# h's turned blocks through memory in four transfers, and a new order for h, h1, the splits and the first banks

## The diff under test

The turned blocks go out to four tensors in memory, in one transfer each, and from there by features into their places, in one transfer each. ScalarE's sums for the next pair may overwrite the blocks once they are out. In the first pair the sums, h and the turning are put between the copies of the product of W_V and W_O. In the repeated pairs the order of the copies of the grams, of h and of h1 is changed on ScalarE, and on VectorE the turning alternates with h1's remainders, and each of v's last remainders goes ahead of two of h's. In the start other banks are used, h is turned earlier, the second form's mirrored part is made inside the first pair, and eight warming matmuls stand where seven stood. The names of the new semaphores and one wait in the last pair are left out below.

```diff
         PLACES += [("out_ready", j) for j in range(4)]
-        Y_SPARE = {("yl_lo", 3): (gram[1][1], ("hT_lo", DC, 0, DC)),
+        Y_SPARE = {("yl_lo", 3): (gram[1][1], ("y_lin", GP, -1, GP)),
                    ("yg_lo", 3): (gram[1][1], ("yl_lo", DC, 0, DC))}
...
         x_next, blocks = x_in
+        spilled = [nc.dram_tensor(f"spilled{a}", [P, DC, P], F32).ap() for a in range(C)]
         turned_blocks = blocks[:].rearrange("p c d -> p (c d)").rearrange("p (b c j) -> p b c j", c=C, j=Q)
...
         turned_bank = [ring[0][:], ring[1][:], ring[2][:], flat(rows)]
-        low_banks = [(ring[0][:], ring[1][:]), (ring[2][:], flat(rows))]
+        low_banks = [(ring[0][:], ring[1][:]), (GRAMS[0], GRAMS[2])]
+        first_turned = [ring[2][:], flat(rows), ring[0][:], ring[1][:]]
         def low_place(kind, j):
...
             return low_banks[kind][1][:, (j - 1) * P:(2 * j - 1) * P]
-        WARM = 7
+        WARM = 8
         LAST = PAIRS - 1
...
                 after(sp, "turned", C, p - 1, C)
+                for a in range(C):
+                    after(sp, f"moved_{a}", 16, p - 2, 16)
+                    sp.dma_start(spilled[a].rearrange("(q i) m n -> i m q n", i=Q),
+                                 turned_blocks[a * Q:(a + 1) * Q].rearrange("p (m q) c j -> p m q (c j)", q=C)
+                                 ).then_inc(S[f"spilled_{a}"], 16)
                 after(sp, "mm_q", C, p - 1, C)
                 for a in range(C):
-                    for b in range(C):
-                        sp.dma_start(f(hT_of[par][1])[b * Q:(b + 1) * Q, :, a * P:(a + 1) * P],
-                                     turned_blocks[a * Q:(a + 1) * Q, b::C].rearrange("p m c j -> p m (c j)")
-                                     ).then_inc(S[f"moved_{a}"], 16)
+                    after(sp, f"spilled_{a}", 16, p - 1, 16)
+                    sp.dma_start(f(hT_of[par][1])[:, :, a * P:(a + 1) * P], spilled[a]).then_inc(S[f"moved_{a}"], 16)
             by_rows = lambda w: w.rearrange("(c r) e -> r c e", r=P)
...
                 pe.wait_ge(S[f"a_{KIND[kind]}_hi"], DC)
-                pe.wait_ge(S["wn_g_lo"], 4 if kind == G else 2)
+                if kind == G:
+                    pe.wait_ge(S["a_g_lo"], 3)
+                else:
+                    pe.wait_ge(S["wn_g_lo"], 2)
                 for j in range(1, DC):
...
                         after(pe, "hT_hi", DC, p, DC)
+                    if kind == L and isinstance(p, int) and p == 0:
+                        pe.wait_ge(S["hT_lo"], (3, 4, 4, 4)[j])
+                        if j == 3:
+                            pe.wait_ge(S["a_g_lo"], DC)
                     a_hi, a_lo = a_form[kind]
...
                     after(pe, "k_ready", GP, q, b + 1)
-                    after(pe, "hT_lo", DC, q + 1, DC)
+                    after(pe, "y_lin", GP, q, GP)
                     for m in range(NC):
...
                     project_y(p, par, L, (0, 1))
-                    pe.wait_ge(S["a_g_low"], DC - 1)
+                    form_low(G)
                     project_y(p, par, L, (2, 3))
...
                     pe.wait_ge(S["a_g_lo"], DC)
+                    pe.wait_ge(S["a_g_low"], DC - 1)
                     pe.wait_ge(S["a_g_twice"], DC - 1)
...
                     convolve_last(j, passes)
-            pe.wait_ge(S["c_ident"], 2)
             pe.wait_ge(S["c_ones"], 3)
...
                 pe.matmul(turned_bank[3], ones_r[:], ones_r[:, 0:1].to_broadcast([P, D]), start=True, stop=True)
+            pe.wait_ge(S["c_ident"], 2)
             for j in range(DC):
...
             form_rows(L, 2)
+            form_rows(L, 3)
             turn_weights(G, 2)
             turn_weights(G, 3)
-            form_rows(L, 3)
             form_rows(G, 0)
...
             form_rows(G, 2)
+            pe.wait_ge(S["h_ready"], C)
+            for j in range(DC):
+                if j < 2:
+                    pe.wait_ge(S["wn_g_lo"], j + 3)
+                else:
+                    pe.wait_ge(S["a_l_low"], DC - 1)
+                for c in range(C):
+                    mm = pe.transpose(first_turned[j][:, c * P:(c + 1) * P], h[:, c, j * P:(j + 1) * P], ident[:])
+                mm.then_inc(S["mm_t"], 1)
             form_rows(G, 3)
-            for j in range(DC):
-                pe.wait_ge(S["h_ready"], C)
-                pe.wait_ge(S["a_g_lo"], j + 1)
-                for c in range(C):
-                    mm = pe.transpose(GRAMS[j][:, c * P:(c + 1) * P], h[:, c, j * P:(j + 1) * P], ident[:])
-                mm.then_inc(S["mm_t"], 1)
-            form_low(G)
             pe.wait_ge(S["c_ones"], 3)
...
                     rows_a = slice(a * P, (a + 1) * P)
-                    after(act, f"moved_{a}", 16 * C, p - 1, 16 * C)
+                    after(act, f"moved_{a}", 16, p - 1, 16)
                     act.activation(hT_of[par][0][:, :, rows_a], f(hT_of[par][1])[:, :, rows_a], ACT.Copy,
...
                     after(act, f"ld_x_{a}", 16, p, 16)
-                    after(act, f"moved_{a}", 16 * C, p - 2, 16 * C)
+                    after(act, f"spilled_{a}", 16, p - 2, 16)
                 for c in range(C):
                     act.activation(blocks[:, c, :], x_next[:, c, :], ACT.Copy, accum_out=sum_x[:, c:c + 1]).then_inc(S["x_summed"], 1)
+            def sum_deviations(p):
                 after(act, "x_mean", 1, p - 1, 1)
...
             turned_weights_hi(L)
-            turned_weights_hi(G)
+            turned_weights_hi(G, (0, 1))
             form_hi(L, range(DC))
+            turned_weights_hi(G, (2, 3))
+            raw_hi(wv_s, raw_v, "ld_wv", "c_wv_hi", (0, 1))
             normalise_h(0)
-            raw_hi(wv_s, raw_v, "ld_wv", "c_wv_hi", (0, 1))
             form_low(L)
+            halve_first(lambda j: first_turned[j])
             raw_hi(wv_s, raw_v, "ld_wv", "c_wv_hi", (2, 3))
             form_hi(G, range(DC))
-            halve_first(lambda j: GRAMS[j])
-            form_low(G)
             def first_pair():
...
                     raw_hi(wo_s, raw_o, "ld_wo", "c_wo_hi", (j,))
+                    if j == 1:
+                        form_low(G)
                 split_y(0, 0, G, range(DC))
...
                 act.activation(scal[:, SIGMA:SIGMA + 1], scal[:, LSIG:LSIG + 1], ACT.Exp).then_inc(S["c_exp"], 1)
+                act.wait_ge(S["c_wv_lo"], DC)
+                sum_x_next(1)
                 for j in range(DC):
+                    if j == 1:
+                        sum_deviations(1)
+                    if j == 3:
+                        normalise_h(1)
                     act.wait_ge(S["mm_wvo"], j + 1)
...
                     act.activation(w_vo[2][:, j, :], ring_bank("x1_ready", j), ACT.Copy, scale=0.5).then_inc(S["c_vo_half"], 1)
-                act.wait_ge(S["c_wv_lo"], DC)
-                sum_x_next(1)
                 copy_q(0, range(C))
-                normalise_h(1)
             def kernel_and_y(p, par):
...
                     sum_x_next(p + 1)
+                    sum_deviations(p + 1)
                     copy_q(p, (0,))
                     normalise_h(p + 1, (0, 1))
+                    normalise_h1(p - 1, (0,))
                     copy_q(p, (1,))
-                    normalise_h(p + 1, (2, 3))
-                    normalise_h1(p - 1, (0,))
+                    normalise_h(p + 1, (2,))
+                    normalise_h1(p - 1, (1,))
+                    normalise_h(p + 1, (3,))
                     copy_q(p, (2,))
-                    normalise_h1(p - 1, (1, 2))
+                    normalise_h1(p - 1, (2, 3))
                     copy_q(p, (3,))
-                    normalise_h1(p - 1, (3,))
                 split_hi(p, "mm_v", "v_lo", v[0], "v_hi", (0,))
...
                 split_hi(p, "mm_v", "v_lo", v[0], "v_hi", (2,))
-                halve(p + 1, 1 - par, (2, 3))
+                halve(p + 1, 1 - par, (2,))
                 split_hi(p, "mm_v", "v_lo", v[0], "v_hi", (3,))
+                halve(p + 1, 1 - par, (3,))
             def last_pair():
...
                                              in1=f(hT_of[par][1])[:, :, rows_a], op0=ALU.mult, op1=ALU.add).then_inc(S["hT_lo"], 1)
-            def turn_blocks(p):
-                for c in range(C):
+            def turn_blocks(p, cs=range(C)):
+                for c in cs:
                     after(dve, "h_ready", C, p, c + 1)
...
                     dve.bn_stats(st[:, c, :], src[:, c, :]).then_inc(S[made], 1)
-            def load_statistics():
-                for c in range(C):
+            def load_statistics(cs):
+                for c in cs:
                     dve.wait_ge(S[f"ld_x_{c}"], 16)
...
                     dve.tensor_scalar(right, f(right), 2.0, None, ALU.mult).then_inc(S[f"a_{KIND[kind]}_twice"], 1)
-            dve.sem_inc(S["out_ready"], C)
-            for c in range(C):
-                dve.sem_inc(S[f"st_out_{c}"], 16)
             dve.memset(ones[:], 1.0).then_inc(S["c_ones"], 1)
...
             dve.tensor_copy(ones_r[:], ones[:]).then_inc(S["c_ones"], 1)
```

(46 more changed lines are left out.)

## The program it belongs to

```python
h  = relu(layernorm(x))
zl, zg, v = h @ W_lang.T, h @ W_grav.T, h @ W_V.T
A_l = relu(normalise(zl) @ normalise(zl).T)            # cosines, diagonal set to 0
A_g = exp(-dist2(zg, zg) / (2 * sigma**2))             # diagonal set to 0
K   = w_l * rownorm(A_l * adj) + (1 - w_l) * rownorm(A_g * adj)
x   = x + (K @ v) @ W_O.T
h1  = relu(layernorm(x))
out = x + (adj * adj).T @ h1 + bias
```

## Baseline

| what | before |
|---|---|
| time, median of 3 (lowest to highest) | 820.46 us (819.71 to 820.99) |
| the profiled execution's own time, and its span | 819.7 us, 818.0 us |
| TensorE (PE) busy | 791.8 us, 97% of the span |
| VectorE (DVE), ScalarE (ACT), GpSimd (POOL) busy | 606.2, 473.8, 211.8 us |
| transfers inside SBUF, `turns<-x_in` | 240 of 64 KB, 2.1 us from issue to landing |
| four matmuls of 512 columns at the full clock | 0.91 us |

### One profiled run, no edit

How to read it: one execution, slowest core, us unless ns; L and a number is a source line. 1 busy time by engine, 2 the same in 40 slices (tenths; PEclk the granted TensorE clock), 3 DMA queues, 4 the chain that set the end, 5 groups by cost and what they waited for, 6 DMA issues and landing times.

```text
span 818.0 us, 12521 instructions
## 1 busy us (share of the span) xinstructions
PE 791.8 (97%) x3740; PEld 650.3 (79%) x3740; DVE 606.2 (74%) x1606; ACT 473.8 (58%) x946; POOL 211.8 (26%) x265
## 2 busy tenths in 40 slices
PE   8998999999999999999999999999999999999995
PEld 8886787878788787878878787887878788787884
DVE  4826768687786868788686878868687886868676
ACT  4755555746655574665556565555656565565452
POOL 1000050232405023230602323060332306033433
PEclk9999999999999999999999999999999999999998
DMA  8203316043252504225250422525042252504202
GB/s 283 52 1 67 89 37 170 6 114 87 51 154 39 166 6 120 79 51 154 42 164 8 118 79 51 154 43 162 10 123 73 51 154 45 160 12 117 79 0 105
DMA packets 66099, 71.05 MB, mean 87 GB/s; under 512 B 7328, under 2 KB 40352, under 8 KB 66080
## 3 DMA queue, kind: packets, MB, share of 16 engines
q1 hardware_dynamic: 65792, 70.28, 32.5%
q10 hardware_dynamic: 288, 0.52, 0.2%
HBM read 38.27 MB, written 16.78 MB: 67 GB/s over the span
## 4 chain that ended last, share of the span: by engine, by line
PE 66%; DVE 23%; ACT 4%; issue 4%; SPq 1%; DMA 0%; DVEq 0%; POOL 0%; POOLq 0%
PE gram L284 21%; PE ring L284 15%; PE ring L345 11%; PE ring L347 5%; DVE h1s_lo L968 4%; PE gram L345 4%; PE gram L347 4%; DVE turns L827 3%; DVE v_lo L802 3%; DVE kernels L896 2%; DVE kernels L867 2%; ACT kernels L662 2%; DVE adj_raw L862 2%; PE gram L375 2%; PE gram L430 2%
## 5 line engine op out<-in xcount | busy, mean ns | idle before, releaser
L284 PE MATMUL gram<-turns 128*128 128x512 f32 x512 | 160.5, 389 | 0.0
L577 ACT ACTIVATE turns<-ring 128x512 fp32r<-128x512 f32 x102 | 60.9, 598 | 140.9 <-PE ring L347 131.0
L284 PEld LDWEIGHTS gram<-turns 128*128 128x128 f32 x512 | 96.1, 188 | 19.9
L284 PE MATMUL ring<-w_vo_hi,turns 128*128 128x512 f32 x256 | 104.1, 406 | 0.0
L1191 POOL TENSOR_SCALAR c_less_mean<-c_sum_x 128x4 f32<-128x4 f32 x15 | 3.6, 242 | 385.5 <-ACT x_in L614 348.1
L284 PE MATMUL ring<-w_vo_half,turns 128*128 128x512 f32 x256 | 100.4, 392 | 0.0
L284 PE MATMUL ring<-w_vo_lo,turns 128*128 128x512 f32 x256 | 100.3, 392 | 0.0
L284 PE MATMUL gram<-y_low,turns 128*128 128x512 f32 x256 | 99.6, 389 | 0.0
L1204 POOL TENSOR_TENSOR x<-x,bias_b 128x512 f32<-128x512 f32 x60 | 86.0, 1463 | 4.4 <-DVE c_fac_l L888 4.4
L802 DVE TENSOR_TENSOR y_low<-ring,turns 128x512 fp32r<-128x512 f32 x102 | 68.6, 685 | 19.0 <-ACT turns L577 16.9
L637 ACT ACTIVATE q_sb<-gram 128x512 f32<-128x512 f32 x64 | 38.1, 598 | 57.9 <-PE gram L284 57.8
(11 more groups left out here) (222 smaller groups left out, 1792.3 us busy)
## 6 DMA issues: line engine op xcount, KB each, us to landing
x_in<-in_x SPq DMA_DIRECT2D x68, 256.0 KB, 4.5
turns<-x_in SPq DMA_DIRECT2D x240, 64.0 KB, 2.1
x<-in_x SPq DMA_DIRECT2D x60, 256.0 KB, 5.6
out<-x SPq DMA_DIRECT2D x58, 256.0 KB, 2.1
kernels<-in_w_lang_t SPq DMA_DIRECT2D x2, 512.0 KB, 4.5
x<-in_w_grav_t SPq DMA_DIRECT2D x2, 512.0 KB, 6.9
x_in<-in_w_v SPq DMA_DIRECT2D x1, 1024.0 KB, 9.9
q_sb<-in_w_o_t SPq DMA_DIRECT2D x1, 1024.0 KB, 11.9
```

Source lines behind the costliest of these rows:

```text
L284: mm = pe.matmul(dst, lhs(a, t), rhs(b, t), start=(t == 0 and (a, b) == passes[0]), stop=(t == terms - 1 and (a, b) == passes[-1]))
L577: act.activation(dst, src, ACT.Copy).then_inc(S[done], 1)
```

## Timing with the edit

Faster: a run takes 3.1% less time than it did.

The changed kernel took 794.53 us (median of 4 runs, 794.18 to 795.09) against 820.39 us before: a ratio of 0.9686, with a 95% interval of 0.9669 to 0.9702. The span of the profiled execution went from 818.0 to 793.1 us: 24.9 us, where the medians differ by 25.9; single executions of the kernel before lay between 819.71 and 820.99 us.

What follows compares the result with a forecast made beforehand. TensorE, busy for 97% of the span, was taken as the bound. Repeated pairs 11 to 14 us, first pair 5.5 plus about 1, start 0 to 1: about 19 us off 820.5; predicted 802 us, range 797 to 809.

Steps and rivals of the forecast that it cites:

- three places: Where the change shortens TensorE's waits: the repeated pairs, the first pair and the start, about 19 us in sum.
- the stops in the repeated pairs: TensorE's stops before the second and third products with adj shrink by 0.8 to 1.0 us, 14 times: 11 to 14 us.
- the first pair: Blocks land near 71 us instead of 80.8, returning 5.5 us, and about 1 us more from VectorE's diagonals.
- the start: Reordering closes gaps of some 0.3 us each, the eighth warming matmul costs about 0.5 us: together 0 to 1 us.
- The diagonals' term: First pair: VectorE's diagonals no longer stand behind the turning, about 1 us.
- The clock term: First pair: the clock's fall to a mean of 0.93 over 25 us after TensorE's stop, about 1.8 us, is returned.
- The prediction's rival: Pairs: outward transfers land late and hold ScalarE's halvings ahead of v's parts, about 830 us; chance of slower 0.03.
- Its price of about 830 us: Cost if late outward transfers hold ScalarE: 1 us in each of 15 pairs on top of the rest lost.

## Looking back

### Why the prediction was right in kind and short in size

**The main cause.** TensorE stopped twice in each repeated pair, ahead of the second and the third product with adj, because VectorE made the third and fourth remainder of v too late for them: the products are written into the PSUM banks that these remainders are the last to read. The change moved VectorE's work so that these remainders are ready in time, and a pair, from its first y to the next one's, went from 47.61 to 46.36 us: 1.24 us, 14 times, 17.4 of the 24.9 us between the two spans (818.0 and 793.1 us). Two parts of the change do this, each by itself. With v's remainders put ahead of h's alone, the kernel before took 800.83 us and a pair 46.40; with h and h1 reordered alone it took 805.13 us and a pair 46.53. With both undone in the changed kernel, it took 813.14 us and a pair 47.60, as before the change. The prediction counted on v's remainders alone; it did not see that the order of h and h1 gives nearly as much. With v's order alone taken back, the changed kernel still took only 798.01 us and a pair 46.53.

**Right: where TensorE waits.** The prediction said that only waits of TensorE count, and that there are three places: the stops in the repeated pairs, the first pair, and the start. The time came from these three, and the last pair gave nothing.

**The step that failed: the size of the stop in a repeated pair.** The prediction's own numbers were 0.25 us lost ahead of the second product and 1.80 less 0.91 ahead of the third, together 1.14 us; it then took 0.8 to 1.0, which leaves a part of the stops standing. Measured: 1.24 us, all of the stop. The part held back was wrong, since the fourth remainder ended at 399.41 us, 0.3 us ahead of the third product at 399.73, and about 0.1 us was missed: in the trace before, the first matmul after a stop is followed by the next after 0.34 us (414.10 to 414.44, 415.90 to 416.24), not 0.23, and the second of these lay outside the 1.80 us. Over 14 pairs the forecast was 11 to 14 us, the chip gave 17.4. This is the largest part of the miss: some 5 us. With it alone put right, the prediction's sum would have come to about 796 us, still above the 794.53 measured; the start below gave the rest, and the first pair took some of it back.

The list of waits would have been worse: it shows 0.6 us of the 1.24. In it a matmul of 512 columns is 0.39 us long, while such matmuls start 0.23 us apart, so a stop shows some 0.16 us too short, and one of 0.25 us hardly at all.

**Also too small: the start.** The prediction gave 0 to 1 us; the first matmul of the product of W_V and W_O came 2.6 us earlier. In five traces of kernels with the new start it came at 39.24 to 39.80 us, in three with the old one at 41.52 to 42.37, so 1.7 us is the least. In the first 40 us TensorE's idle time fell by 1.6 us, from 3.0 to 1.4. By the list of its waits, three gaps of 0.5, 0.3 and 0.3 us closed, much as the prediction had it, and the wait for the `ones` that the warming matmuls read fell from 1.9 to 1.4 us, which it did not count: VectorE now makes them ahead of its semaphore increments. The rest was busy time, such as 2.56 us for twelve turns of weights, then 1.96; what shortened it was not tried. That the eighth warming matmul costs 0.5 us, as the prediction had it, was neither shown nor ruled out: with seven, in a single run, the first y came 0.2 to 0.5 us earlier, about as much as traces of one start differ.

**Too large: the first pair.** The prediction had the whole stop of 3.7 us vanish, and with it the fall of the clock, about 1.8 us, and 1 us because VectorE's diagonals no longer stand behind the turning: 6.5 us. Measured: 3.4 us up to the next pair's y, and 1.6 us more in that pair, 5.0 in all. The diagonals' term held: the wait of 1.1 us there is gone. The clock term held too: the granted clock in 80 to 105 us went from 0.93 to 1.00, and pair 1 gained 1.6 us more than the pairs after it. But a stop of 1.5 us stays, and it was overlooked: in the first pair no products with adj stand between v and the next y, so TensorE waits while ScalarE rounds v's fourth part (0.60 us) and VectorE makes its remainder (0.69 us), whatever the transfers do. That this term was 1.5 us too large and the start's some 2 us too small is luck: the two errors nearly cancel. The three terms together were 5.5 us short. Of the other 2 us, one is that the forecast took 18.5 us off where the middles of its terms add up to 19.5, and one that the medians lie 25.9 us apart and the two profiled executions 24.9.

**Right: the transfers cost nothing. But they give nothing either.** The prediction had them part of the first pair's gain, four issues each way instead of sixteen. With the sixteen transfers inside SBUF put back into the changed kernel, it took 794.40 us against 794.53. What is left to have freed the first pair is that h was turned during the product of W_V and W_O, at 52.8 us instead of 68.5: with the sixteen transfers back, their issues ended at 72.9 us, and ScalarE waited for none of them. That follows by elimination; no run undid the early turning alone. The order of v's remainders has a share: alone in the kernel before, it cut that stop from 3.7 to 2.4 us, and without it the changed kernel stopped for 1.8 us, not 1.5. The prediction's rival, that transfers through memory come late and hold ScalarE, did not occur: the kernel moved 86.8 MB instead of 71.1, and TensorE's waits name no transfer. Its price of about 830 us does not add up either: 1 us in each of 15 pairs, with all the rest lost, would be about 835 us.

**Why an order of unrelated work decides it.** VectorE takes its instructions in order. In the kernel before, ScalarE had rounded v's fourth part at 413.73 us, but the remainder began at 415.16, behind two remainders of h; TensorE reads those in the gram products from 435.98 us on, and waits for them at the earliest ahead of y's fourth product at 421.94. The Trainium skill, in "PSUM — Partial Sum Buffer", section "Engine vs sequencer instructions", says that the queues of ScalarE and VectorE are strictly first in, first out. The trace agrees: from 413.73 to 415.16 us the operation had its input and VectorE ran what stood ahead of it. There are two ways out: move the urgent operation ahead of the others, or have the engine arrive earlier, by taking two of h1's remainders (2.4 us) out of the stretch before, where they stood between the masks and v. With the order of h and h1 alone the fourth remainder began 1.15 us after the first product, and not 2.23. The change did both, where one would nearly have done.

### What to carry to other kernels

Where an engine works through a list in order, look for operations whose reader is already waiting, behind operations whose reader comes later (here over 6 us), and size the stop by the starts of the matmuls around it, against the same stretch without a stop, not by the wait that the list shows. If the starts give 1.14 us and the order takes the cause away with time to spare, forecast 1.14 and not a cautious part of it. And when a change has several parts, do not add up what each would give: here two parts gave 1.21 and 1.07 us a pair alone, and 1.24 together, and the part that the change was named for gave nothing.

### What the runs showed of the chip

The granted clock behind TensorE's stop ahead of pair 1 went with the length of that stop. In the changed kernel, and in it with the sixteen transfers put back or with seven warming matmuls, a stop of 1.5 us was followed by a pair only 0.1 us longer than later ones (46.45 to 46.47 against 46.35 to 46.36), at a granted clock of 1.00 in 60 to 80 and in 80 to 105 us. Stops of 1.8 (in two kernels), 2.4, 3.7 and 3.9 us in five other kernels, each with a granted clock of 0.93 or 0.94 in one of these two windows, were followed by a pair about 1.7 us longer than the later ones (48.23 against 46.53 and 49.35 against 47.60, 48.06 against 46.40, 49.31 against 47.61, 48.23 against 46.53), and so all cost about the same. These kernels differ in more than the stop, and no run changed the stop alone.

Behind the stop of 3.7 us the first four matmuls of y took 1.67 us (82.91 to 84.58); behind that of 1.5 us they took 1.02 (76.91 to 77.93). The Trainium skill, in "TensorE: Matmul & The Clock Gate", section "Part 1: The HAM clock gate (the "warmup" mystery)", has two levels for the clock, 1.2 and 2.4 GHz. By it, a window at 1.00 was at the upper level throughout, and a mean of 0.93 has a part at the lower.
